# A 7-product gate/up stage starts with three 8-product steps, and W_down gets four buffers

### What is the reference?

```
x: 1024 tokens x 512, float32; sequence b (32 tokens) uses adapter idx[b]
gate = x @ W_gate.T + 0.5 * (x @ A_gate[idx].T) @ B_gate[idx].T      # 512 -> 1376
up   = x @ W_up.T   + 0.5 * (x @ A_up[idx].T)   @ B_up[idx].T
act  = silu(gate) * up
down = act @ W_down.T + 0.5 * (act @ A_down[idx].T) @ B_down[idx].T  # 1376 -> 512
s    = softmax(down @ router.T + router_bias);  w = s kept at its 8 largest of 64, else 0
out  = x + down * sum(w) + w @ expert_bias
```

### What does the change do?

The first three F steps (`PLAIN`) are made as six units of one token block and one step each, gate and up, with all four block products and no sums. The sums X1 to X4 are made by VectorE during them, with two buffers in place of four. The other eight steps keep the seven products. W_down gets four raw buffers, the two new ones in the space of the weight sums; the adapter rows of block 1 and the two later copies of x move from SyncE's queue to GpSimd's. The split of the later x moves from W_down steps 9 and 10 to 15 and 16, that of the expert bias from 6 to 14.

```diff
+PLAIN = 3
+UNITS = ((0, 0), (0, 1), (0, 2), (1, 0), (1, 1), (1, 2))
+NS = FC - PLAIN
+PIECES = ("B11_0", "A11", "B11_1", "A21", "B21_0", "A12", "B21_1", "A22", "W1", "B12", "B22", "W2", "X1", "X2", "X3", "X4")
-            x_sum = sb("x_sum", [P, 4, KC, BT], home=first)
+            x_sum = sb("x_sum", [P, 2, KC, BT], home=first)
...
         def wd_raw(i):
-            return w_raw[1][:, (i % 2) * H:(i % 2 + 1) * H]
+            return (w_raw[1], w_sum)[i % 4 // 2][:, (i % 2) * H:(i % 2 + 1) * H]
...
             def load_wd(i):
-                if i >= 2:
-                    sp.wait_ge(step_lo, i - 1)
+                if i >= 4:
+                    sp.wait_ge(step_lo, i - 3)
...
-            for i in range(2, STEPS):
+            for i in range(4, STEPS):
                 load_wd(i)
-                if i < 6:
-                    load_a_dn(1, 4 * (i - 2), 4)
...
+            def load_a_dn():
+                pool.wait_ge(w_used, NS)
...
+                        pool.dma_start(a_dn1[:, start + k, :],
...
+                pool.dma_start(x_again[:, :, :], x_t[:, :, 0:BT]).then_inc(again_loaded, 16)
+                pool.dma_start(x_last[:, :, :], x_t[:, :, BT:2 * BT]).then_inc(last_loaded, 16)
...
-                if i in (9, 10):
-                    x_split(2 * (i - 9))
+                if i in (15, 16):
+                    x_split(2 * (i - 15))
...
+            def x_sum_of(n):
...
+                nc.vector.tensor_tensor(x_sum[:, n % 2, :, :], left, right, ALU.subtract).then_inc(x_summed, 1)
...
+            def plain_act(n):
+                blk, j = UNITS[n]
+                dve.wait_ge(plain_silu, n + 1)
+                dve.wait_ge(plain_up, n + 1)
+                nc.vector.tensor_tensor(act_f[:, act_at(blk, j), :], banks[UNIT_BANKS[n][1]][:, :], (s11, c12)[n % 2][:, :],
+                                        ALU.mult).then_inc(act_done[blk], 1)
...
+            def plain_half(n, half):
+
+                blk, j = UNITS[n]
+                for m, (block0, block1) in enumerate(((A11, A12), (RAWS, A22))):
+                    for c in range(half * KC, (half + 1) * KC):
...
+                        last = three(banks[UNIT_BANKS[n][m]][:, :], w, [x_lora(blk, c, k) for k in range(2)], start=c == 0)
+                return last
...
             def p1_of(j):
-                pe.wait_ge(w_lo, j - 1)
-                pe.wait_ge(s11_done, j - 2)
+                pe.wait_ge(w_lo, nth(j))
+                if j < PLAIN + 3:
+                    pe.wait_ge(t_masked, t_count(1, 0))
+                    pe.wait_ge(act_done[1], PLAIN)
...
+            plain_half(0, 0)
+            plain_half(0, 1)
+            early("W1")
+            plain_half(1, 0)
+            plain_half(1, 1)
+            early("B12")
+            plain_half(3, 0)
             a_x(0)
...
+            early("B22")
+            plain_half(3, 1).then_inc(plain_used, 1)
+            plain_lora(0)
+            plain_lora(1)
+            early("W2")
+            pe.wait_ge(act_done[0], 1)
+            plain_half(2, 0)
+            plain_half(2, 1)
+            plain_lora(2)
+            pe.wait_ge(act_done[0], 2)
+            plain_half(4, 0)
+            plain_half(4, 1).then_inc(plain_used, 1)
+            pe.wait_ge(t_masked, t_count(0, 1))
+            plain_half(5, 0)
             a_x(1)
...
+            plain_half(5, 1).then_inc(plain_used, 1)
+            for n in range(PLAIN, len(UNITS)):
+                plain_lora(n)
+            for j in range(PLAIN, FC):
+                p1_of(j)
```

More of the change, by code:

```diff
@@ L60, in piece, with nth, act_at @@
     return PIECES.index(name) + 1
+def nth(j):
+    return j - PLAIN + 1
+def act_at(blk, j):
+    if j < PLAIN:
+        return 12 + 4 * blk + j
+    return (15, 19, 20, 21, *range(12))[BLOCKS * (j - PLAIN) + blk]
 class Part:
@@ L116, in build @@
         idx = [sb(f"idx{s}", [P, GROUPS], I32) for s in range(2)]
-        row_sum = sb("row_sum", [P, TC])
-        row_inv = sb("row_inv", [P, TC])
-        top8 = sb("top8", [P, TC, 8])
         with ExitStack() as first:
             x_raw = sb("x_raw", [P, HC, TOKENS], home=first)
-            x_sum = sb("x_sum", [P, 4, KC, BT], home=first)
[L124 to L127, removed]
+            x_sum = sb("x_sum", [P, 2, KC, BT], home=first)
+            a_gu = sb("a_gu", [P, BATCH, A_GU], home=first)
+            agu_s = [sb(f"agu_{k}", [P, MATS * HC, BB * RANK], F32R, home=first) for k in ("hi", "lo")]
+        act_f = sb("act_f", [P, BLOCKS * FC, BT])
         a_dn0 = sb("a_dn0", [P, BB, A_DN])
+        rest = sb("rest", [P, TC, E])
         with ExitStack() as first:
@@ L144, in flat @@
             return rows.rearrange("p g n -> p (g n)")
-        a11_raw = flat(b_raw[1][:, 0:1, :])
-        a11_s = [flat(b_s[1][k][:, 0:1, :]) for k in range(2)]
+        w2_s = [flat(xs[X4][:, k, :, :]) for k in range(2)]
         wr = b_raw[0][:, 0, :].rearrange("p (c e) -> p c e", e=E)
@@ L171, in build @@
         x_in1 = [sem(f"x_in1{h}") for h in range(2)]
-        a11_in = [sem(f"a11_in{j}") for j in range(3)]
-        a12_in = [sem(f"a12_in{j}") for j in range(2)]
-        a2_in = [sem(f"a2_in{j}") for j in range(2)]
+        w0_in = [sem(f"w0_in{n}") for n in range(4)]
+        w1_in = sem("w1_in")
         w_loaded = [sem(f"w_loaded{s}") for s in range(2)]
         b_loaded = [sem(f"b_loaded{s}") for s in range(2)]
-        wd_loaded = [sem(f"wd_loaded{s}") for s in range(2)]
+        wd_loaded = [sem(f"wd_loaded{s}") for s in range(4)]
         a_gu_in = [sem(f"a_gu_in{g}") for g in range(GROUPS)]
-        a_gu_in0 = sem("a_gu_in0_pool")
+        a_gu_pool = [sem(f"a_gu_pool{g}") for g in range(GB)]
         a_dn_in = [sem(f"a_dn_in{b}") for b in range(BLOCKS)]
@@ L207, in build @@
         t_lo = sem("t_lo")
+        plain_used = sem("plain_used")
+        plain_gate = sem("plain_gate")
+        plain_up = sem("plain_up")
+        plain_silu = sem("plain_silu")
         p1_done = sem("p1_done")
@@ L288, in agu_at @@
             at = (g % GB) * P
-            return agu_s[g // GB][k][:, :, at:at + P].rearrange("p c (b r) -> p c b r", r=RANK)
+            return agu_s[k][:, :, at:at + P].rearrange("p c (b r) -> p c b r", r=RANK)
         def by_chunk(bank):
@@ L320, in load_a_gu, with load_a_dn, load_w @@
                     sp.dma_start(a_gu[:, start + k, :], a_gu_tab[bass.ds(which[k], 1), :, :].rearrange("a p n -> (a p) n")).then_inc(loaded, 16)
-            def load_a_dn(blk, start, count):
-                which = [adapter_of(blk * BB + start + k) for k in range(count)]
+            def load_a_dn(start, count):
+                which = [adapter_of(start + k) for k in range(count)]
                 for k in range(count):
-                    sp.dma_start(a_dn[blk][:, start + k, :], a_dn_tab[bass.ds(which[k], 1), :, :].rearrange("a p n -> (a p) n")).then_inc(a_dn_in[blk], 16)
+                    sp.dma_start(a_dn0[:, start + k, :], a_dn_tab[bass.ds(which[k], 1), :, :].rearrange("a p n -> (a p) n")).then_inc(a_dn_in[0], 16)
+            def load_w(j):
+                if j <= 4:
+                    sp.wait_ge(early_lo, piece(("A22", "W1", "W2")[j - 2]))
+                else:
+                    sp.wait_ge(w_lo, nth(j - 2))
+                    sp.wait_ge(w_summed, nth(j - 2))
+                sp.dma_start(w_raw[j % 2][:, :], w_gu[j, :, :]).then_inc(w_loaded[j % 2], 16)
             load_x(0)
@@ L347, in _ @@
                     load_a_gu(g * ROWS + k, 4, a_gu_in[g])
[L349 to L357, removed]
+            for j in range(4, FC):
                 load_w(j)
-                if 4 <= j < 8:
-                    sp.wait_ge(agu_lo, GROUPS)
-                    load_a_dn(0, 4 * (j - 4), 4)
+                if 5 <= j < 9:
+                    sp.wait_ge(ax_done, MATS * BLOCKS)
+                    load_a_dn(4 * (j - 5), 4)
             def load_wd(i):
-                if i >= 2:
-                    sp.wait_ge(step_lo, i - 1)
[L366 to L371, removed]
+                if i >= 4:
+                    sp.wait_ge(step_lo, i - 3)
+                sp.dma_start(wd_raw(i), w_dn[i % FC, :, :]).then_inc(wd_loaded[i % 4], 16)
+            sp.wait_ge(w_lo, NS)
+            for i in range(4):
+                load_wd(i)
             sp.wait_ge(b_lo, FC)
@@ new lines, in gather_b @@
+            def gather_b(q):
+                if q >= 2:
+                    pool.wait_ge(b_lo, q - 1)
+                at = idx[q % 2]
+                if q < PLAIN:
+                    for k, (blk, j) in enumerate(UNITS[2 * q:2 * q + 2]):
+                        nc.gpsimd.tensor_scalar(at[:, GB * k:GB * (k + 1)], idx_base[:, GB * blk:GB * (blk + 1)],
+                                                j * ADAPTERS * RANK, None, ALU.add).then_inc(idx_step, 1)
+                    pool.wait_ge(idx_step, 2 * (q + 1))
+                else:
+                    nc.gpsimd.tensor_scalar(at[:, :], idx_base[:, :], q * ADAPTERS * RANK, None, ALU.add).then_inc(idx_step, 1)
```

(155 more changed lines are left out.)

422 lines of the change are left out of this document (165 added, 257 removed).

### What does the profiler show before the change?

One profiled execution on the slowest core, in us unless ns is written; L12 is line 12 of the kernel. 1 busy time (PEld: TensorE's weight loads), 2 busy tenths in 40 slices (PEclk: granted clock), 3 DMA queues, 4 the chain that ended last, 5 costly groups with the idle time before them and its releaser, 6 DMA issues.

```text
span 312.0 us, 4133 instructions
## 1 busy us (share of the span) xinstructions
PE 277.9 (89%) x1391; PEld 229.1 (73%) x1391; DVE 194.4 (62%) x293; ACT 112.5 (36%) x185; POOL 119.9 (38%) x125
## 2 busy tenths in 40 slices
PE   7737883987999999999999999976999988799995
PEld 5525583966888888888888889855889777568863
DVE  3994937275767767676786674454385464885354
ACT  5283315050531514315235151353455442331420
POOL 0947865018476586575854300020000000950011
PEclk9957895795999999999999999999999997999995
DMA  7733452004334243223222302558622202123003
GB/s 225 244 106 98 126 188 67 0 7 144 100 101 129 67 147 103 67 84 87 83 85 69 118 0 54 142 145 264 223 68 69 67 1 67 35 74 128 0 2 134
DMA packets 21240, 30.61 MB, mean 98 GB/s; under 512 B 2980, under 2 KB 12580, under 8 KB 21220
## 3 DMA queue, kind: packets, MB, share of 16 engines
q1 hardware_dynamic: 18228, 22.88, 23.6%
q0 software_dynamic: 2560, 7.08, 8.0%
q10 hardware_dynamic: 432, 0.39, 0.4%
HBM read 28.25 MB, written 2.10 MB: 97 GB/s over the span
## 4 chain that ended last, share of the span: by engine, by line
PE 53%; DVE 6%; SPq 5%; issue 2%; DMA 1%; ACT 1%; ACTq 0%
PE ps L1015 16%; PE ps L1016 15%; PE ps L1017 15%; DVE w_lo L708 3%; PE ps L1178 2%; SPq L315 2%; SPq L325 2%; DMA w_raw<-w_dn 1%; PE ps L1201 1%; PE ps L1200 1%; DVE b_lo L708 1%; PE ps L1218 1%; SPq L366 1%; ACT w_hi L492 1%; PE ps L1171 0%
## 5 line engine op out<-in xcount | busy, mean ns | idle before, releaser
L1015 PE MATMUL ps<-xs,w_hi 128*128 128x512 f32 x152 | 64.3, 423 | 13.4 <-ACT p L492 5.5
L1016 PE MATMUL ps<-xs,w_hi 128*128 128x512 f32 x152 | 63.2, 416 | 0.0
L1017 PE MATMUL ps<-xs,w_lo 128*128 128x512 f32 x152 | 62.8, 413 | 0.0
L1015 PE MATMUL ps<-b_hi,w_hi 128*128 128x256 f32 (+1 forms) x132 | 48.5, 368 | 9.1 <-DVE w_lo L708 9.1
L437 POOL DMA_INDIRECT b_raw<-b_tab,idx x44 | 49.0, 1114 | 13.1 <-issue 10.1
L1015 PEld LDWEIGHTS ps<-xs,w_hi 128*128 128x128 f32 x152 | 30.6, 201 | 23.4 <-DVE xs L708 8.7
L1016 PE MATMUL ps<-b_lo,w_hi 128*128 128x256 f32 (+1 forms) x132 | 47.6, 360 | 0.0
L1017 PE MATMUL ps<-b_hi,w_lo 128*128 128x256 f32 (+1 forms) x132 | 47.3, 358 | 0.0
L454 POOL TENSOR_TENSOR down<-down,wsum 128x512 f32<-128x512 f32 (+1 forms) x8 | 9.0, 1140 | 82.1 <-ACT wsum L492 82.1
L1015 PEld LDWEIGHTS ps<-b_hi,w_hi 128*128 128x128 f32 x132 | 25.2, 191 | 16.0 <-DVE w_lo L708 12.4
L1017 PEld LDWEIGHTS ps<-xs,w_lo 128*128 128x128 f32 x152 | 30.5, 201 | 7.5
(11 more groups left out here) (118 smaller groups left out, 476.4 us busy)
## 6 DMA issues: line engine op xcount, KB each, us to landing
w_raw<-w_dn SPq DMA_DIRECT2D x22, 256.0 KB, 2.6
w_raw<-w_gu SPq DMA_DIRECT2D x9, 512.0 KB, 3.3
a_dn<-a_dn_tab SPq DMA_DIRECT2D x32, 88.0 KB, 1.9
a_gu<-a_gu_tab SPq DMA_DIRECT2D x28, 64.0 KB, 1.9
x_raw<-x_t SPq DMA_DIRECT2D x4, 256.0 KB, 4.3
x_raw<-x_t SPq DMA_DIRECT2D x2, 512.0 KB, 6.3
x_again<-x_t SPq DMA_DIRECT2D x1, 1024.0 KB, 6.8
x_last<-x_t SPq DMA_DIRECT2D x1, 1024.0 KB, 6.6
```

The costliest lines, as they stand in the source:

```text
L1015: pe.matmul(out, w[0], x[0], start=start, stop=False, skip_group_check=True)
L1016: pe.matmul(out, w[0], x[1], start=False, stop=False, skip_group_check=True)
L1017: return pe.matmul(out, w[1], x[0], start=False, stop=stop, skip_group_check=True)
```

### What were the times without the change?

| | us |
|---|---|
| median of three runs | 311.74 |
| profiled execution, its own time | 313.74 |
| its span in the trace | 312.0 |
| TensorE busy (PE) | 277.9 |
| VectorE busy (DVE) | 194.4 |
| ScalarE busy (ACT) | 112.5 |
| GpSimd busy (POOL) | 119.9 |

### Did it help?

New time over old: 0.9192, so faster.

The changed kernel takes 287.32 us (median of four runs, 285.42 to 288.29) against 312.7 us in the same comparison: a ratio of 0.9192, 95% interval 0.9101 to 0.9283, or 25.4 us less. The prediction was 293 us, range 285 to 303. The profiled execution took 285.42 us, with a span of 283.7 us.

The account below looks back on a forecast made before the run. Up to about 83 us the chip was taken to wait for data, not TensorE. The terms, 311.7 - 16 (front) - 4 (W_down) + 2 (moved x split), gave 293.7; it predicted 293 us, range 285 to 303.

Parts of the forecast that it names:

- a gain of 16 us: Front, first three F steps: with waiting for sums gone, the fourth F step starts near 72, a gain of 16 us.
- the old start of the fourth step: Front before the change: chain returns every 12.63 us, last at 188.8; eight steps are 101, so a start near 88.
- 12 us for waits and half clock: New front: 12 us left for masked adapter results, bank wait before the fourth step, first pieces and half clock.
- a best case of 60: New front: 33.7 us of 512-column matmuls, 8.6 low-rank, 11.5 adapter products; 54 us from 6.44, so 60 at best.
- five gaps of the old front: Old front: waits of 5.53, 1.36, 1.92, 3.90 and 2.69 us are for sums of W and x, and go.
- the half clock behind the gaps: Old front: half clock behind the waits goes with them; a 512-column matmul comes every 0.427 us there, against 0.234.
- 4 us for more buffers and a queue without adapter rows: W_down, 190 to 214 us: SyncE issues adapter rows between loads; four buffers on their own queue should return 4 us.
- The loss behind the router: Behind the router: split of the last x moves where VectorE is busy 17.44 of 23 us; 1 to 2 us lost.
- 16 + 4 - 2: Whole kernel: front gains 16 us, W_down gains 4, the moved split of the last x loses 2.

### Why was the prediction right in its figure, and what it mis-sized and misread?

**The main cause.** Of the 28.3 us between the two profiled executions, 22.5 are the front, the first three F steps: the fourth F step starts at 66.8 us in place of 89.3, although the front has 18 matmuls of 512 columns more (4.2 us). On TensorE the gaps behind the warm-up shrank from 19.1 to 4.2 us, and what was lost at half clock from some 14 to some 2 us. (The half clock is an estimate: the front from its first matmul, less gaps, less matmuls at 0.234 and 0.12 us each, their pace at the full clock in these traces.) TensorE had waited for a VectorE that GpSimd's additions held up, and for adapter rows that came late in the lists, and had run at half clock behind these waits.

Three kernels that keep seven products in every step show it. They leave out the early sums and multiply raw blocks in their place, so they tell where the time went and are no kernels to use. Without the early sums the fourth step started at 78.9 us; with GpSimd making its early sums again, and nobody reading them, at 87.0. So the running of those sums alone cost 8.1 us in the profiled executions (the medians, 304.24 and 310.50 us, differ by 6.3), and 7.0 of the 8.1 were lost by 28.8 us, behind VectorE's splits. Without the sums, and with adapter splits and loads in better places on top, it started at 73.2 us. That is 16.1 of the 22.5 us with seven products in every step.

In the changed kernel both causes are gone. GpSimd's first addition starts at 27.9 us in place of 9.9, since no early step needs it, and the adapter rows of the second token block are split by 41.7 us, 11 us ahead of the product that uses them. (The changed kernel also issues four more of the early adapter loads from GpSimd's queue.) GpSimd's and VectorE's timelines in the changed kernel:

```profile
27.89 0.89 POOL L411 TENSOR_TENSOR w_sum<-w_raw 128x256 f32<-128x256 f32 x1
```

```profile
39.39 2.35 DVE L709 TENSOR_TENSOR agu_lo<-a_gu,agu_hi 128x1024 fp32r<-128x1024 f32 x2
```

**What is left of the front.** The last 6.4 us (73.2 to 66.8) lie between that seven-product front and the eight-product one, and no single run isolates them; the account that follows is read from the two traces and was not tested. The seven-product front has 11.8 us of gaps on TensorE behind the warm-up, among them 0.89 and 2.69 us on combining additions, 1.92 and 0.48 on operands of x, 1.12 on a piece of W, 1.65 on ScalarE's copy of a first product; the changed one has 4.2. It also runs about 3 us longer at half clock. Together that is some 11 us, less the 4.2 us of added matmuls. The units on raw pieces have no combining additions and no sums to split, so there is less for TensorE to wait on.

**Front: direction right, size short, reason partly wrong.** The prediction gave the front a gain of 16 us, and it was 22.5. Two terms were off. It put the old start of the fourth step near 88, where 89.3 is measured. And it left 12 us for waits and half clock in the new front over a best case of 60, where 6.8 were needed.

The step that failed in its reasoning is the cause of the waits. It put five gaps of the old front (5.53, 1.36, 1.92, 3.90 and 2.69 us) down to waiting for sums of W and x. With the sums left out, those of 1.92, 3.90 and 2.69 us stayed as long as they were (1.91, 3.90 and 2.69), that of 1.36 was 1.11, and only that of 5.53 was gone. The 3.90 us gap at 53 us came from the place of the adapter splits: with that one move, the kernel before took 308.16 us, ratio 0.9813, and its fourth step started at 82.6. The 2.69 us gap is a combining addition. The 5.53 us gap did stand behind a sum. ScalarE's list had the copy that TensorE waited for behind the heads of X1 and X2, and VectorE made these sums late, as this line of ScalarE's timeline in the kernel before shows:

```profile
16.54 1.06 ACT L492 ACTIVATE xs<-x_sum 128x1024 fp32r<-128x1024 f32 x1 [6.54 <-DVE x_sum L914]
```

But with the sums made and unread there was a gap of 5.93 us in its place, for VectorE's splits of raw blocks. The finished sums are hardly waited for: the fourth step started at 87.0 us with the sums unread, against 87.9 and 89.3 in two profiles of the unchanged front. The sums cost by running beside VectorE. It is partly luck that the front gained so much: the remedy, raw pieces in place of sums, also took GpSimd's early additions away, which the prediction did not count.

**Half clock.** The prediction counted the half clock behind the gaps as part of the loss, and the traces agree. In the kernel before, behind gaps of 0.90 and 1.04 us near 46 and 48 us, the matmuls of 256 columns came every 0.21 us in place of 0.12, and so they went on, through the gap of 3.90 us, up to about 58. With the adapter splits earlier and that gap gone, the clock was back at 51. The same small gaps do not always bring it: in the kernel without the sums, gaps of 0.90 and 1.05 us left the pace at 0.12, and only the gap of 3.90 us halved the clock. And the half clock does not add to the gaps one to one. The unchanged front ended at 89.3 us with 19.1 us of gaps and some 14 lost at half clock (mean granted clock 0.83), and, in the kernel with W_down's part changed alone, at 87.9 with 23.1 us of gaps and some 9 lost (0.90): where TensorE was slower, it waited less for the operands that came next.

**W_down: right in kind, 1.3 us short.** The prediction gave 4 us for more buffers and a queue without adapter rows, and the stretch to the router shrank by 5.3, to 51.6 us with TensorE busy in all of it. This part alone, on the kernel before, gave the same 51.6 us (the kernel took 307.99 us). With two raw buffers in place of four it was 54.5: 2.95 us belong to the second pair of buffers. The other 2.4 are probably SyncE's, which no longer issues adapter rows between the loads; no run isolates that.

**The loss behind the router does not show.** The prediction took 1 to 2 us for the split of the last x, moved to a stretch where VectorE is busy 17.44 of 23 us. The rest of the kernel took 63.8 us against 64.3. That does not rule out a small loss: in the eight profiled kernels with a front other than the changed one the rest varied from 61.9 to 65.0 us, and the 65.0 is the one that has the moved splits. VectorE's timeline in the kernel before shows where the splits found room:

```profile
260.53 0.41 DVE L708 TENSOR_TENSOR w_lo<-a_dn,w_hi 128x256 fp32r<-128x256 f32 x1
266.20 0.69 DVE L708 TENSOR_TENSOR b_lo<-act_f,b_hi 128x512 fp32r<-128x512 f32 x1 [5.25 <-ACT w_hi L492]
```

and after the change:

```profile
230.68 1.22 DVE L709 TENSOR_TENSOR x_lo<-x_last,x_hi 128x1024 fp32r<-128x1024 f32 x1
...
234.19 1.22 DVE L709 TENSOR_TENSOR x_lo<-x_last,x_hi 128x1024 fp32r<-128x1024 f32 x1
236.78 0.69 DVE L709 TENSOR_TENSOR b_lo<-act_f,b_hi 128x512 fp32r<-128x512 f32 x1 [1.37 <-ACT w_hi L495]
```

VectorE stood idle for 5.25 us in one piece there; the two splits of 1.22 us went into it, and 1.37 us of idle time are left ahead of the next instruction. What was weak in the prediction was to price the move by a busy share, where the timeline has a hole.

**The sum.** The prediction's terms, 16 + 4 - 2, make a gain of 18 us; 22.5 + 5.3 + 0.5, or 28.3, were measured in the profiles. All three terms erred the same way, so nothing cancelled. The medians differ by 25.4, and 287.3 us lies in the lower part of the range of 285 to 303.

### What carries over to other kernels?

When an engine's instructions of one shape have two lengths, look at what its neighbours do at that moment before counting the waits behind it: GpSimd's early sums cost this kernel 6 to 8 us by running, whoever needs them. A cheaper scheme (seven products for eight) should start where its extra operands are ready for free, and the first steps may do better with the plain one. Where a list is in fixed order, a small move (one split ahead of another) can be worth as much as a rewrite, until the next late load in the list ends the gain.

### What did the runs show of the hardware?

- VectorE's subtraction of two SBUF tiles takes 0.42 us for 256 elements, 0.69 for 512 and 1.22 for 1024 alone, and up to 2.66, 1.8 and 3.4 us beside GpSimd's additions. One with an operand in PSUM kept its 0.68 us beside them. The timelines of VectorE and GpSimd behind the router of the changed kernel:

```profile
239.09 1.48 DVE L709 TENSOR_TENSOR w_lo<-a_dn,w_hi 128x256 fp32r<-128x256 f32 x1
240.50 0.68 DVE L886 TENSOR_TENSOR x_again<-ps,x_again 128x512 f32<-128x512 f32 x1
241.10 1.17 DVE L709 TENSOR_TENSOR b_lo<-act_f,b_hi 128x512 fp32r<-128x512 f32 x1
242.19 1.77 DVE L709 TENSOR_TENSOR w_lo<-w_sum,w_hi 128x512 fp32r<-128x512 f32 x1
```

```profile
238.58 1.71 POOL L461 TENSOR_TENSOR down<-down,wsum 128x512 f32<-128x512 f32 x1
240.37 1.35 POOL L486 TENSOR_TENSOR x_again<-x_again,down 128x512 f32<-128x512 f32 x1
241.69 1.73 POOL L461 TENSOR_TENSOR down<-down,wsum 128x512 f32<-128x512 f32 x1
```

- Slowed subtractions ended only some time after the GpSimd addition beside them: 0.28 us after for 256 elements (240.57 against 240.29 us), 0.54 for 512 (243.96 against 243.42), and 1.08 for 1024 (16.51 against 15.43, in the kernel before). That is not much less than each takes alone. It looks as if VectorE did most of its work behind GpSimd's addition, in place of both going on at a lower rate; no run tests that.
- The Trainium skill, page "SBUF — State Buffer", section "Who interferes with whom", says that a VectorE instruction with two SBUF inputs contends with a GpSimd instruction that reads SBUF, and that one with at most one SBUF input, outside the two-port modes, does not. The traces agree with both halves: 1.77 against 0.69 us with two (512 elements), 0.68 us unchanged with one operand in PSUM.
- In the kernel before, the granted clock was at half behind gaps of no more than 0.90 and 1.04 us, after a stretch in which TensorE had been busy (39.0 to 45.0 us, clock 1.00). In the kernel without the sums, gaps of 0.90 and 1.05 us behind an equally busy stretch left it at the full 2.4 GHz.
